# Cache rows by block gathers into one DRAM table, and a reordered front stage of a four-layer kernel

## What was changed

For batches 8 to 31 the row gathers are replaced by gathers of whole 16-row blocks (16 KB) into SBUF, which are written on ("tabulated") to the DRAM tensor that also takes the new rows; their patches then fetch all 128 rows there. Batches 0 to 7 keep their row gathers. The block that a batch's window ends in goes to the same table by a transfer of its own. Window rows lie in a ring by position modulo 128, so the mask is built on VectorE in eight forms and two constant inputs go. The search for overwriting rows works by blocks. The angles' range reduction and the rotary tables move from VectorE to GpSimd. On TensorE z is made as two 64-partition halves, five extra products go ahead of the first load, the five on line 833 go, and the order of the front is new. Lines that prepare indices, and the reuse of SBUF, are cut from the diff.

```diff
+PAIRS = TILES // 2
+EXTRA = B * BLOCK
+BY_ROW, PART = 8, 12
+TABLE = TOK + EXTRA + (B - BY_ROW) * WINDOW
...
+            sp.dma_start(low_sb[:, 0:LOW_A], low[:, 0:LOW_A]).then_inc(s_lowA, 16)
             sp.dma_start(Wb_sb[:], WbT.rearrange("p (c n) -> p c n", c=C)).then_inc(s_wb, 16)
-
-            for got, gathered, rows, wrote in ((s_w1g, w1_sb, w1_rows, s_w1d), (s_w2g, w2_sb, w2_rows, s_w2d)):
-                sp.wait_ge(got, 16)
-                sp.dma_start(rows, gathered[:]).then_inc(wrote, 16)
-            sp.wait_ge(z_bd, 2)
-            for rows, wrote, bd, done in ((w2_rows, s_w2d, bd2, s_bd2), (w1_rows, s_w1d, bd1, s_bd1)):
+            sp.dma_start(low_sb[:, LOW_A:], low[:, LOW_A:]).then_inc(s_lowB, 16)
+
+            for ready, gathered, rows, wrote in ((a_w1, w1_sb, w1_rows, s_w1d), (a_w2, w2_sb, w2_rows, s_w2d)):
+                sp.wait_ge(ready, 1)
+                sp.dma_start(rows, gathered).then_inc(wrote, 16)
+            for rows, wrote, own, done in ((w1_rows, s_w1d, w1_own, s_w1o), (w2_rows, s_w2d, w2_own, s_w2o)):
                 sp.wait_ge(wrote, 16)
-                for j in range(BT):
-                    src = rows.rearrange("(n j) (k c) -> j k n c", j=BT, k=T)[j]
-                    sp.dma_start(bd[T * j:T * j + T, :, T * j:T * j + T], src).then_inc(done, 16)
+                sp.dma_start(own, rows.rearrange("(n j) (k c) -> (j k) n c", j=BT, k=T)).then_inc(done, 16)
             sp.dma_start(Wo_sb[:], WoT.rearrange("p (h n) -> p h n", h=HH)).then_inc(s_wo, 16)
-            new_tiles = new_rows.rearrange("(i p) n -> p i n", p=P)
-            for j in range(TILES // 2):
+            sp.wait_ge(s_blk[2], 16)
+            sp.dma_start(new_rows[TOK:TOK + EXTRA].rearrange("(b r) n -> b (r n)", r=BLOCK), last_blocks[:]).then_inc(s_ext, 16)
+            for m in range(2):
+                sp.wait_ge(s_blk[m], 16)
+
+            def tabulate(part):
+                for q in range(G):
+                    b0 = BY_ROW + PART * part
+                    row0 = TOK + EXTRA + WINDOW * PART * part + 2 * BLOCK * q
+                    at = dram(new_rows, (WINDOW * 2 * KW, PART), (1, 2 * BLOCK * 2 * KW))
+                    to = bass.AP(tensor=at.tensor, offset=at.offset + row0 * 2 * KW, ap=at.ap)
+                    sp.dma_start(to, blocks[B * q + b0:B * q + b0 + PART, :, :].rearrange("p m n -> p (m n)")).then_inc(s_tab[part], 16)
+
+            new_tiles = new_rows[0:TOK].rearrange("(i p) n -> p i n", p=P)
+
+            def store(j):
                 sp.wait_ge(v_k, j + 1)
                 sp.wait_ge(a_kv, 2 * j + 2)
                 sp.dma_start(new_tiles[:, 2 * j:2 * j + 2, :], qkv[:, 2 * j:2 * j + 2, QW:]).then_inc(s_new, 16)
+
+            tabulate(0)
+            for j in range(TILES // 2):
+                store(j)
+            tabulate(1)
...
+            cache_blocks = cache.rearrange("(n r) c -> n (r c)", r=BLOCK)
+            n_blocks = cache.shape[0] // BLOCK
+
+            def gather_blocks(m, out_, rows):
+
+                nc.gpsimd.indirect_dma_start(
+                    out_, None, cache_blocks,
+                    bass.IndirectOffsetOnAxis(ap=look_idx[rows, m:m + 1].bitcast(U32), axis=0),
+                    bounds_check=n_blocks - 1, oob_is_err=False).then_inc(s_blk[m], 16)
+
+            pool.wait_ge(v_idx, 1)
+            gather_blocks(2, last_blocks[:], slice(0, B))
+            pool.wait_ge(s_w1o, 16)
+            pool.wait_ge(s_w2o, 16)
+            for m in range(2):
+                gather_blocks(m, blocks[:, m, :], slice(0, P))
...
+                    bounds_check=TABLE - 1, oob_is_err=False).then_inc(s_own[i], 16)
                 for b in range(BT * i, BT * i + BT):
-                    pool.wait_ge(s_hist[b], 16)
+                    if b < BY_ROW:
+                        pool.wait_ge(s_hist[b], 16)
+                    else:
+                        pool.wait_ge(s_tab[(b - BY_ROW) // PART], 16 * G)
...
+                        bounds_check=TABLE - 1, oob_is_err=False).then_inc(s_patch[b], 16)
+
+            pool.wait_ge(v_scale, 1)
+            pool.wait_ge(a_sin, 1)
+            for w in range(2):
+                for table, scale, fn in ((rot_same, plus1, 0), (rot_cross, cross1, 1)):
+                    nc.gpsimd.tensor_tensor(free(table[:, 0, w, :], (2 * HD, TILES), (HALF, 2), (1, HALF)),
+                                            free(cossin[:, 0, fn, :], (2 * HALF, TILES), (0, 2), (1, HALF)),
+                                            free(scale[:, w, :], (0, TILES), (HALF, 2), (1, HALF)), ALU.mult).then_inc(g_rot, 1)
+            for b in range(BY_ROW):
                 gather(b)
             pool.wait_ge(v_patch, 1)
+            nc.gpsimd.memset(PTbd, 0.0).then_inc(z_PTbd, 1)
+            pool.wait_ge(s_ext, 16)
             pool.wait_ge(s_new, 16 * (TILES // 2))
             for i in range(TILES):
...
+            for k in range(PAIRS):
+                for half in range(2):
+                    act.wait_ge(p_x1, 2 * k + half + 1)
+                    nc.scalar.copy(x1[:, k + PAIRS * half, :], x1_ps[2 * (k % 2) + half]).then_inc(a_x1, 1)
+                if k == 1:
+                    act.wait_ge(g_ang, 1)
+                    nc.scalar.activation(cossin[:], ang[:], ACT.Sin).then_inc(a_sin, 1)
+                    nc.scalar.activation(unread[:], eps[:], ACT.Sqrt)
+                if k == 2:
+                    act.wait_ge(p_M, 1)
+                    act.wait_ge(z_M, 1)
+                    for j in range(BT):
+                        rows = slice(T * j, T * j + T)
+                        nc.scalar.copy(M_sb[rows, :, T * j:T * j + T], M_ps[rows, :, :]).then_inc(a_M, 1)
...
+            dve.wait_ge(p_look, 1)
+            for m in range(3):
+                last = nc.vector.scalar_tensor_tensor(out=near[:, m, :], in0=all_ps, scalar=looked[:, m:m + 1], in1=order[:],
+                                                      op0=ALU.is_equal, op1=ALU.mult)
+            link(last)
+            link(nc.vector.tensor_tensor(step01[:], near[:, :, 0:B], near[:, :, 2 * B:3 * B], ALU.subtract))
+
+            link(nc.vector.tensor_tensor(rows_best[:], free(from_row[:], (0, 3), (B, BLOCK), (1, B)),
+                                         free(step01[:], (B, 3), (0, BLOCK), (1, B)), ALU.mult))
+            link(nc.vector.tensor_tensor(rows_best[:], rows_best[:], free(near[:, 0, 2 * B:], (RUNS * B, 3), (0, BLOCK), (1, B)),
+                                         ALU.add))
+            dve.wait_ge(p_z, 1)
+            nc.vector.tensor_tensor(zm[:].rearrange("p (b t) -> p b t", t=T), z_ps[:, :].rearrange("p (b t) -> p b t", t=T),
+                                    free(mask0[:], (1, B // 2), (0, T)), ALU.mult).then_inc(v_zm, 1)
...
-            def find(part):
-
-
-                dve.wait_ge(a_near, COLS_AT_ONCE * (part + 1))
-                cols = slice(COLS_AT_ONCE * part, COLS_AT_ONCE * (part + 1))
-                to_all = above[:, cols, :]
-                link(nc.vector.tensor_tensor(to_all, free(run_reach[:], (0, COLS_AT_ONCE), (1, RUNS * B)), to_all,
-                                             ALU.is_gt))
-                link(nc.vector.tensor_tensor(to_all, to_all, free(run_shift[:], (0, COLS_AT_ONCE), (1, RUNS * B)),
-                                             ALU.mult))
-                link(nc.vector.tensor_reduce(best[:, cols], to_all, AX_X, ALU.max))
...
+            for j in range(BT):
+                nc.vector.tensor_scalar(sel_sb[:, j, :].rearrange("p (g t) -> p g t", t=T), free(cv("t_eye"), (0, G), (1, T)),
+                                        cv("group")[:, T * j:T * j + 1], MASKED, ALU.mult, ALU.mult)
+            nc.vector.tensor_scalar(shifted[:], inblk[:, B:NCOL], -1.0, float(WINDOW), ALU.mult, ALU.add)
+            nc.vector.tensor_scalar(bad[:, :, WINDOW:], free(cv("slot"), (0, TILES), (1, T)), cv("t"), None, ALU.is_gt)
+            link(nc.vector.tensor_scalar(last_bad[:], iv("lens_col")[:, B:NCOL], -1.0, float(WINDOW - 1), ALU.mult, ALU.add))
+            link(nc.vector.tensor_scalar(last_bad[:], last_bad[:], cv("t"), None, ALU.max))
+            link(nc.vector.tensor_tensor(ahead[:], free(cv("slot"), (0, TILES), (1, WINDOW)), free(shifted[:], (1, TILES), (0, WINDOW)),
+                                         ALU.add))
+            link(nc.vector.tensor_single_scalar(ahead[:], ahead[:], WINDOW - 1, ALU.bitwise_and))
+            nc.vector.tensor_tensor(bad[:, :, 0:WINDOW], ahead[:], free(last_bad[:], (1, TILES), (0, WINDOW)),
+                                    ALU.is_le).then_inc(v_mask, 1)
...
+            pe.wait_ge(z_ones, 1)
+            for _ in range(5):
+                nc.tensor.matmul(bank[7][:, :], ones[:], free(ones[:], (0, 4), (1, P)), start=True, stop=True)
+            pe.wait_ge(s_lowA, 16)
...
+            nc.tensor.matmul(all_ps, ones[:], look_all[:, 0:RUNS * B], start=True, stop=True)
+            nc.tensor.matmul(own_ps, cv("same"), look_own[:, 0:RUNS * TILES], start=True, stop=True).then_inc(p_look, 1)
```

(179 more changed lines are left out.)

268 lines of the change are left out of this document (119 added, 149 removed).

## The computation

```python
# x: (32, 32, 256) float32, 32 batches of 32 tokens
x = x + base(x) + lora(x)        # base: W_base (256x256); lora: x Wt^T A[e]^T B_w[e]^T Wp^T * scaling[e], rank 16, 4 adapters
x = x + einsum('bct,bcd->bdt', x, W1[subject])       # 32x32 matrix of 8, by batch
x = x + einsum('bct,bcd->bdt', x, W2[condition])     # 32x32 matrix of 200, by batch
# attention with a paged cache: 8 query heads, 4 key heads of 32, window of 128 positions
q, k, v = x Wq^T, x Wk^T, x Wv^T                      # q and k: RMS norm and rotary position
slot, off = pos // 16, pos % 16                       # pos = kv_len[b] + t
k_blocks[table[b, slot], :, off] = k                  # tables are random: batches may share a block,
v_blocks[table[b, slot], :, off] = v                  # and a later batch's row wins
k_all, v_all = k_blocks[table], v_blocks[table]       # read after all writes
x = x + softmax(mask(q k_all^T / 16)) v_all Wo^T
```

## Where the time went without the edit

| | |
|---|---|
| Median of three runs | 141.83 us (140.63 to 142.01) |
| The profiled execution | 140.67 us, span 138.9 us |
| Busy in the span | PE 118.3 (85%), DVE 101.7 (73%), ACT 91.3 (66%), POOL 87.0 (63%) |
| PE busy from 10 to 60 us | 49.6 us of 50 |
| PE busy from 60 to 80 us | 13.5 us of 20; granted clock 0.85, 0.50, 0.97 and 1.00 in its four quarters |
| PE busy from 80 to 130 us | 48.3 us of 50 |
| Step from tile to tile (four batches) in the attention loop, 81 to 123 us | 8.05 to 8.23 us |
| A store of new rows, from issue to landing | 4.8 us (median of four) |
| The chain that ended last | PE 33%, POOL 31%, issue 17%, DVE 8%, ACT 4%, DMA 4% |
| Last part of the index search on VectorE | 40.7 to 44.3 us, then 1 us of small operations |
| Last addition of the key rotation, last addition of the first query rotation | 54.62 us, 59.29 us |

### Its profile

How to read it: one execution, slowest core, us unless ns; L and a number is a source line. 1 busy time by engine, 2 the same in 40 slices (tenths; PEclk the granted TensorE clock), 3 DMA queues, 4 the chain that set the end, 5 groups by cost and what they waited for, 6 DMA issues and landing times.

```text
span 138.9 us, 2827 instructions
## 1 busy us (share of the span) xinstructions
PE 118.3 (85%) x874; PEld 85.6 (62%) x874; DVE 101.7 (73%) x246; ACT 91.3 (66%) x317; POOL 87.0 (63%) x88
## 2 busy tenths in 40 slices
PE   0059999999989999942879979999999999999972
PEld 0055234557579888821756658678776767877641
DVE  0689999906999899971388569977899676773842
ACT  3000957665476769871768886987869798787720
POOL 5599368877787778777787777878778770000000
PEclk9999999999999999996589999999999999999999
DMA  4995252233333387931020211121110211010102
GB/s 131 428 371 146 38 151 76 76 110 111 97 106 98 92 189 197 367 119 43 22 70 15 58 33 29 24 71 48 46 42 5 85 28 43 5 38 0 44 1 76
DMA packets 9214, 12.92 MB, mean 93 GB/s; under 512 B 4605, under 2 KB 6801, under 8 KB 9008
## 3 DMA queue, kind: packets, MB, share of 16 engines
q0 software_dynamic: 3552, 6.12, 15.7%
q1 hardware_dynamic: 5088, 3.97, 9.6%
q10 hardware_dynamic: 560, 2.65, 5.7%
HBM read 13.96 MB, written 2.36 MB: 118 GB/s over the span
## 4 chain that ended last, share of the span: by engine, by line
PE 33%; POOL 31%; issue 17%; DVE 8%; ACT 4%; DMA 4%; POOLq 0%; ACTq 0%; DVEq 0%
POOL hist L361 23%; PE bank L949 8%; PE bank L1005 4%; PE bank L988 4%; PE bank L931 4%; PE bank L947 4%; POOL hist L373 3%; PE bank L973 3%; DMA ints_sb<-ints 2%; PE bank L965 2%; DMA hist<-new_rows,patch_idx 2%; PE bank L927 2%; ACT qbd L486 2%; ACT PTbd L500 1%; POOL w_sb L345 1%
## 5 line engine op out<-in xcount | busy, mean ns | idle before, releaser
L361 POOL DMA_INDIRECT hist<-cache,hist_idx x32 | 33.6, 1049 | 12.4 <-issue 9.4
L373 POOL DMA_INDIRECT hist<-new_rows,patch_idx x32 | 33.2, 1037 | 9.7 <-issue 9.7
L474 ACT ACTIVATE shared<-bank,negmax 128x160 f32<-128x160 f32 x64 | 24.6, 389 | 10.0 <-DVE negmax L724 9.1
L724 DVE TENSOR_REDUCE negmax<-bank 128x2 f32<-128x320 f32 x32 | 15.7, 490 | 14.0 <-PE bank L949 13.6
L949 PE MATMUL bank<-shared,qbd 128*128 128x160 f32 x128 | 23.7, 310 | 0.0
L949 PEld LDWEIGHTS bank<-shared,qbd 128*128 128x128 f32 x128 | 20.3, 200 | 0.1
L464 ACT COPY shared<-bank 128x384 f32<-128x384 f32 (+2 forms) x36 | 15.8, 441 | 4.0 <-PE bank L927 3.5
L474 ACT ACTIVATION_READ_ACCUMULATOR shared<-bank,negmax 128x1 f32 x64 | 12.6, 196 | 0.0
L931 PE MATMUL bank<-cst,shared 128*128 128x128 f32 x64 | 12.3, 273 | 0.0
L927 PE MATMUL bank<-cst,hist 128*128 128x128 f32 x32 | 9.5, 298 | 2.8 <-DMA hist<-new_rows,patch_idx 2.8
L947 PE MATMUL bank<-maskr,sel_sb 128*128 128x320 bf16 x32 | 10.1, 315 | 1.8 <-ACT qbd L486 1.5
(11 more groups left out here) (137 smaller groups left out, 255.1 us busy)
## 6 DMA issues: line engine op xcount, KB each, us to landing
xT_sb<-xT ACTq DMA_DIRECT2D x1, 1024.0 KB, 7.7
new_rows<-qkv SPq DMA_DIRECT2D x4, 256.0 KB, 4.8
out<-res SPq DMA_DIRECT2D x8, 128.0 KB, 1.7
low_sb<-low SPq DMA_DIRECT2D x1, 640.0 KB, 7.3
cst<-const ACTq DMA_DIRECT2D x1, 533.5 KB, 4.0
Wqkv_sb<-WqkvT ACTq DMA_DIRECT2D x1, 512.0 KB, 10.7
hist<-cache,hist_idx POOLq DMA_INDIRECT x32, 2.8
sel_sb<-select ACTq DMA_DIRECT2D x1, 512.0 KB, 6.0
```

What stands on the lines that cost most here:

```text
L361: nc.gpsimd.indirect_dma_start(hist[:, b, :], None, cache, bass.IndirectOffsetOnAxis(ap=hist_idx[:, b:b + 1].bitcast(U32), axis=0)).then_i ...
L373: nc.gpsimd.indirect_dma_start(hist[:, b, :], None, new_rows, bass.IndirectOffsetOnAxis(ap=patch_idx[:, b:b + 1].bitcast(U32), axis=0), bo ...
L474: nc.scalar.activation(Pr[:, n % 8, h, :], S_ps[n % 2][:, h, :], ACT.Exp, bias=negmax[:, n % 4, h:h + 1], accum_out=esum[:, g % 2, HH * j ...
L724: nc.vector.tensor_reduce(negmax[:, n % 4, :], S_ps[n % 2], AX_X, ALU.max, negate=True).then_inc(v_max, 1)
```

## A guess before measuring

Two chains were taken to bound the kernel: GpSimd's row gathers, and TensorE's front with the stores. With 8 to 9 us off the start and perhaps 1 us less idling, some 9.5 us less gave 132.3 us, range 127.5 to 137.

## On the chip

New time over old: 1.0915, so slower.

The kernel with the change takes 154.91 us (median of four runs, 152.87 to 155.57) against 141.28 us before (median of four; the table ahead has three of them). The run of 155.57 us counts as slow, and the ratio, 1.0915 with a 95% interval of 1.078 to 1.1051, is of the other three. The kernel is slower by 9%. The profiled execution took 155.16 us, span 153.2 us.

What follows compares the result with a forecast made beforehand.

Steps and rivals of the forecast that it cites:

- 24 row gathers off GpSimd: On GpSimd: taking 24 gathers away, 32 us of its work, is by itself worth about 1 us.
- The shorter front: Before the attention loop: less TensorE work ahead of the first mix brings the first patch 8 to 9 us earlier.
- the first product with the 32x32 mixing matrices: On TensorE in the front: the first mix starts at 31 us instead of 37.91.
- the last keys: At the stores of new rows: the last store goes out near 47 us instead of 54.9.
- the first rotated queries: In the front: the mask work delays them to about 57 us, taking back part of the gain.
- The loop was taken as unchanged: In the attention loop: its work is unchanged, some 8.1 us for four batches, with perhaps 1 us less idling early.
- the forecast 53: At the start of the patches: the first one starts near 53 us instead of 61.3.
- the 77.6: From the first patch to the end of the span: 77.6 us before the change, with the loop's work unchanged.
- the block gathers and the first half of the writing: Ahead of the stores of new rows: both were expected to be done before the first store.
- this very way to the other side: On the new-row stores' queue: 3 MB of blocks hold stores until 63 us or later, about 144 us; slower overall 0.06.

## Looking back

### Why the prediction was wrong

The forecast was 132.3 us, between 127.5 and 137; measured were 154.91 us, against 141.28 us before the change.

**The main cause.** The changed kernel writes 3 MB of gathered cache blocks from SBUF to the DRAM table in transfers of 12 neighbouring partitions. Each packet of 32 KB took 4.9 us there, 6.7 GB/s, and 12 at a time moved some 80 GB/s, so the eight transfers need some 8 x 4.9 = 39 us of the DMA engines. With the same bytes read from every fourth partition instead, a packet took 1.21 us and the kernel 138.64 us, 2.4% faster than before the change (95% interval 1.9% to 3.0%); with the writing left out, and the rows fetched from the cache, it took 131.59 us in one run. The slow writing, not the gathers, turned the gain into a loss.

**How it reached the end.** Half of the writing stood ahead of the stores of new rows on the same queue: the last keys were ready at 47.79 us and their store went out at 61.05. The other half ran beside the first patches (the fetches of the new rows that the attention loop waits for): from the issue of the first tile's patch to its use by TensorE passed 13.1 us instead of 2.7. The attention loop started at 80.9 us instead of 66.7 and took 72.3 us as before (72.2).

**The steps that held.** The forecast took 24 row gathers off GpSimd as worth little by themselves, since TensorE and the stores were as late as the gathers; no run took the gathers away alone, so this was argued only. The shorter front was sound: the first product with the 32x32 mixing matrices was put at 31 us and started at 27.69, the last keys were put at 47 and were ready at 47.79, the first rotated queries at 57 and were ready at 56.72. The loop was taken as unchanged, and it was, to 0.1 us.

With the writing left out the time was 131.59 us against 132.3 forecast, but this agreement is in part luck. The first patch then started at 48.6 us, not at the forecast 53, and from there to the end were 81.0 us, not the 77.6 that the forecast carried over from before: the loop no longer waited for a patch but for the first rotated queries, which were ready at 54.6 us instead of 57. Nor did the forecast count the store of the last blocks, for which ScalarE waits some 5 us (5.5 us in the changed kernel, 5.1 us without the writing of the others); without that writing this store lies on the chain that ended last, with 8.4 us.

**The step that failed.** The forecast expected the block gathers and the first half of the writing to be done before the first store, and its sum had no term for the writing. The gathers landed at 39.6 us, when the first keys were about ready (38.73 us), and a half of the writing took some 20 us. At the 309 GB/s that the kernel before moved in its first 10 us, 1.57 MB for a half would have taken 5 us, by estimate; the transfer's form, 12 neighbouring partitions of 32 KB, was in the diff and was not weighed. The forecast named this very way to the other side, the blocks holding up the stores, at about 144 us, and gave all slower outcomes together a chance of 6%. The missing 11 us are the other effect, which it left out: the writing also slows the patches that it has let start, by 10.4 us for the first (13.1 against 2.7).

**What was ruled out.** With packets of 16 KB from the same partitions a packet took 2.48 us, the same rate, and the kernel 151.58 us. With the stores ahead of the writing the patches started at 51.9 us, but landed late and waited for the table, and the kernel took 152.79 us. With contiguous rows in DRAM instead of a pitch of 128 KB a packet took 4.9 us as before, and the kernel 154.27 us. That fewer packets at once were the help is ruled out by the rates: 12 moved 80 GB/s together, six from spread partitions 162.

The Trainium skill (SBUF — State Buffer, "Door 1: The DMA port swizzle") states that DMA bandwidth depends on how many of 16 SBUF ports the partitions of a transfer reach, and that four neighbouring partitions share one. The runs agree: 12 neighbouring partitions made 4.9 us a packet, partitions four apart 1.21, a factor of 4.05. What they show is that the source partitions decide; the ports themselves are in no row. The Trainium skill (DMA: Bandwidth & Descriptors, "Latency and other measured facts") states that copies between HBM tensors slow down at row pitches of large powers of two: 207 GB/s at 512 KB and 103 at 4 MB, against 214 with a padded pitch. No run here shows that: none had a pitch above 512 KB, at 512 KB a packet took 1.21 us, and a pitch of 128 KB was as slow as 32 KB.

**What stays open.** With the spread writing the kernel still takes 7 us more than without any. Its trace suggests why, 7.1 us of TensorE's waiting for the first tile's patch, but no run tried it. The pitch of 512 KB in DRAM, which came with the spread source, was not tried alone.

### What to carry to other kernels

Cost a DMA by the partitions that it touches as well as by its bytes: a few neighbouring partitions with long rows can be four times as slow as the same rows from partitions spread by four, and here neither smaller pieces nor contiguous rows in DRAM mended it. A slow transfer costs twice, once for what stands behind it on its queue and once for what shares the engines, so that a new order alone only moves the wait. A high DMA busy share with few GB/s is the sign to look for.

### What the runs showed of the hardware

The rate of a packet from 12 neighbouring partitions was 6.6 GB/s for 16 KB (2.48 us) and 6.7 GB/s for 32 KB (4.9 us), and 27 GB/s (1.21 us for 32 KB) from every fourth partition. With the stores first, the same packets came down to a median of 4.26 us, from 5.1 in the first two transfers to 2.6 in the last; why was not tested. A queue's back-pressure shows in the issuing engine: an issue of a store that took 0.36 us on a free queue took up to 4.7 us behind the slow transfers. In the changed kernel TensorE did nothing from 57.2 to 78.6 us; its granted clock was 0.50 from 60 to 80 us and 0.77 from 80 to 90, so the loop began at the lower level.
